# Second attention: value products as a job of a ring of four PSUM banks, and chunks of turned weights given out anew

## The diff under test

The value products of a unit become one job ("pv") of the ring, emptied by ScalarE; the ring gets the bank that `out_acc` had, and so four. The three semaphore counts of the value products go over to the ring's own. Of the chunks (head, chunk) VectorE empties (0, 3), (1, 0) and (1, 2) in place of (0, 2), (1, 1) and (1, 3); chunks (0, 3) and (1, 3) are the short ones, of one tile. The output projection of the first batch moves from step U + 2 to step U + 1. The products that warm TensorE up ahead of the stage go to a score bank.

```diff
-    SLOTS, BANKS, QPAIRS = 4, 3, 4
+    SLOTS, BANKS, QPAIRS = 4, 4, 4
...
-    extra[U + 2].append(("y", 0))
+    extra[U + 1].append(("y", 0))
...
-        pv = [("pv", s - 2, t) for t in range(NT)] if s >= 2 else []
+        pv = [("pv", s - 2)] if s >= 2 else []
...
-    order = lead_in + [j for todo in steps for j in todo if j[0] in ("t", "v", "k", "q", "y")]
+    order = lead_in + [j for todo in steps for j in todo if j[0] in ("t", "v", "k", "q", "pv", "y")]
 
     def emptier(j):
         if j[0] == "t":
-            return "dve" if j[2:] in ((0, 2), (1, 1), (1, 3)) else "act"
-        return "act" if j[0] == "k" else "dve"
+            return "dve" if j[2:] in ((0, 3), (1, 0), (1, 2)) else "act"
+        return "act" if j[0] in ("k", "pv") else "dve"
...
-        out_acc = ps("out_acc", [P, BANK])
...
-                        pe.wait_ge(s_out, U * b + QT * p + q + 1)
+                        wait_emptied(pe, ("pv", U * b + QT * p + q))
...
+                elif j[0] == "pv":
+                    _, d = j
+                    b, p, q = unit(d)
+                    wait_emptied(pe, ("t", d, 1, NC - 2))
+                    wait_emptied(pe, ("t", d, 1, NC - 1))
+                    wait_emptied(pe, ("v", b, p // (HP // 2), NT - 1))
+                    for t in range(NT):
+                        r = KT[t][1]
+                        for i in range(2):
+                            h = 2 * p + i
+                            mm = nc.tensor.matmul(bk_[DH * i:DH * (i + 1), 0:P], v[0:r, t, h * DH:(h + 1) * DH],
+                                                  eT[d % 2][i][0:r, t, :], start=(t == 0), stop=(t == NT - 1),
+                                                  skip_group_check=True)
...
-            def pv(d, t):
-                b, p, q = unit(d)
-                if t == 0:
-                    if d:
-
-                        pe.wait_ge(s_out, d)
...
-            keep_warm(nc, out_acc[:, :], sh.wv1[0][:, 0:P], sh.ctx16[0][0][:, 0:BANK], 6)
+            keep_warm(nc, score[:, 2 * BANK:3 * BANK], sh.wv1[0][:, 0:P], sh.ctx16[0][0][:, 0:BANK], 6)
...
             def copy_turned(j):
                 act.wait_ge(s_filled, jobs.filled(j))
                 if j[1] >= 2:
-                    act.wait_ge(s_pv, j[1] - 1)
+
+                    act.wait_ge(s_filled, jobs.filled(("pv", j[1] - 2)))
...
             def copy_out(d):
                 b, p, q = unit(d)
-                act.wait_ge(s_pv, d + 1)
+                act.wait_ge(s_filled, jobs.filled(("pv", d)))
                 if b:
 
                     act.wait_ge(s_filled, jobs.filled(("y", b - 1)))
-                nc.scalar.activation(outT[:, p, q * P:(q + 1) * P], out_acc[:, 0:P], ACT.Copy).then_inc(s_out, 1)
+                nc.scalar.activation(outT[:, p, q * P:(q + 1) * P], bank[jobs.bank(("pv", d))][:, 0:P],
+                                     ACT.Copy).then_inc(s_emptied["act"], 1)
...
-                    if j[0] == "pv" and j[2] == NT - 1 and s <= UNITS:
+                    if j[0] == "pv":
                         copy_out(j[1])
```

More of the change, by code:

```diff
@@ L1340, in cross_attention_1 @@
         s_norm = sem("weights_normalised")
-        s_pv = sem("pv_done")
-        s_out = sem("outT_ready")
         s_last = sem("last_projection_filled")
@@ L1489, in _ @@
                 for j in todo:
-                    if j[0] in ("t", "v", "k", "q", "y"):
+                    if j[0] in ("scores", "project"):
+                        {"scores": scores, "project": project_last}[j[0]](*j[1:])
+                    else:
                         job(j)
-                    else:
-                        {"scores": scores, "pv": pv, "project": project_last}[j[0]](*j[1:])
         def turned(j):
@@ L1565, in _ @@
                     exp(s, 1)
-            copy_out(UNITS - 1)
             bring_table(nc, sh, ACT.Sqrt)
@@ L1651, in empty @@
                     if b:
-                        dve.wait_ge(s_pv, U // 2 * (half + 1))
+                        dve.wait_ge(s_filled, jobs.filled(("pv", U // 2 * (half + 1) - 1)))
                     r = KT[t][1]
@@ L1657, in empty @@
                     if j[1] >= 2:
-                        dve.wait_ge(s_pv, j[1] - 1)
+                        dve.wait_ge(s_filled, jobs.filled(("pv", j[1] - 2)))
                     dst, src = turned(j)
@@ L1712, in _ @@
                         reciprocal(2 * s - 1)
-                    if j[0] in "tvqy" and emptier(j) == "dve":
+                    if j[0] in ("t", "v", "q", "y") and emptier(j) == "dve":
                         empty(j)
```

## What the kernel has to compute

```python
def _L1_xattn_ref(x, context, mask, Wq, Wkv, Wout, bout):
    kv = context @ Wkv
    k, v = jnp.split(kv, 2, axis=-1)
    q = x @ Wq
    q, k, v = (_split_heads(q), _split_heads(k), _split_heads(v))
    dots = jnp.einsum('bhnd,bhmd->bhnm', q, k) * SCALE
    dots = dots - (1.0 - mask.astype(jnp.float32))[:, None, :, None] * MASK_NEG
    attn = jax.nn.softmax(dots, axis=-1)
    out = jnp.einsum('bhnm,bhmd->bhnd', attn, v)
    b, h, n, d = out.shape
    out = out.transpose(0, 2, 1, 3).reshape(b, n, h * d)
    return out @ Wout + bout
```

## Where the time went without the edit

| | us |
|---|---|
| median of 3 runs (lowest to highest) | 691.68 (690.99 to 691.99) |
| the profiled execution's own time | 693.25 |
| its span on the slowest core | 691.5 |
| spans of the 8 cores | 684.8 to 691.5 |
| TensorE busy (share of the span) | 620.8 (90%) |
| ScalarE busy | 458.0 (66%) |
| VectorE busy | 457.5 (66%) |
| GpSimd busy | 292.6 (42%) |

### Profiler output for the unedited kernel

One profiled execution on the slowest core, in us unless ns is written; L12 is line 12 of the kernel. 1 busy time (PEld: TensorE's weight loads), 2 busy tenths in 40 slices (PEclk: granted clock), 3 DMA queues, 4 the chain that ended last, 5 costly groups with the idle time before them and its releaser, 6 DMA issues. The chain is left out here.

```text
span 691.5 us, 15435 instructions; the slowest of 8 cores (684.8 to 691.5 us)
## 1 busy us (share of the span) xinstructions
PE 620.8 (90%) x5582; PEld 361.2 (52%) x5582; DVE 457.5 (66%) x1084; ACT 458.0 (66%) x1302; POOL 292.6 (42%) x437
## 2 busy tenths in 40 slices
PE   5579999999999797799999999999999999998777
PEld 3334332442222353366666666666666666767535
DVE  3378999888888555566666666666566666565356
ACT  2279999899999753565656565656356566666324
POOL 2002224234446100646463636365575757533304
PEclk9999999999999999999999999999999999999879
DMA  6225840000000001000000001000000000000000
GB/s 104 78 62 115 255 97 1 1 3 1 1 1 1 2 1 35 1 2 1 1 2 1 1 2 31 3 1 2 1 1 6 16 21 2 1 2 1 1 1 16
DMA packets 25729, 15.21 MB, mean 22 GB/s; under 512 B 14387, under 2 KB 23477, under 8 KB 25526
## 3 DMA queue, kind: packets, MB, share of 16 engines
q1 hardware_dynamic: 25654, 14.22, 8.4%
HBM read 10.67 MB, written 0.26 MB: 16 GB/s over the span
## 5 line engine op out<-in xcount | busy, mean ns | idle before, releaser
L791 ACT ACTIVATE a_e<-a_score,a_neg_max 128x256 f32<-128x256 f32 (+1 forms) x416 | 188.9, 614 | 19.3 <-DVE a_neg_max L886 19.2
L1684 DVE TENSOR_SCALAR_CACHE_REDUCE a_e<-a_score,mask_fill 128x577 f32<-128x577 f32 (+1 forms) x128 | 131.7, 1047 | 52.4 <-PE a_score L1450 52.4
L1629 POOL TENSOR_SCALAR a_e<-a_e,a_recip 128x1601 f32<-128x1601 f32 x64 | 102.0, 1604 | 149.9 <-DVE a_recip L1696 149.9
L886 DVE TENSOR_REDUCE a_neg_max<-a_score 128x2 f32<-128x512 f32 (+1 forms) x208 | 136.8, 682 | 36.9 <-PE a_score L688 36.0
L791 ACT ACTIVATION_READ_ACCUMULATOR a_e<-a_score,a_neg_max 128x1 f32 (+1 forms) x416 | 130.7, 348 | 0.0
L1428 PE MATMUL a_bank<-ident,a_e 128*128 128x128 f32 (+1 forms) x832 | 112.0, 280 | 19.0 <-DVE a_eT L1660 11.1
L1532 ACT ACTIVATE a_eT<-a_bank 128x512 f32<-128x512 f32 (+1 forms) x160 | 79.3, 531 | 73.8 <-PE a_bank L1428 73.8
L1428 PEld LDWEIGHTS a_bank<-ident,a_e 128*128 128x128 f32 (+1 forms) x832 | 89.9, 140 | 35.7 <-DVE a_eT L1660 17.7
L1539 ACT ACTIVATE a_e<-a_e,a_least 128x1601 f32<-128x1601 f32 x64 | 103.5, 1621 | 1.6 <-DVE a_least L1691 1.6
L1467 PE MATMUL a_out_acc<-a_eT,v 128*64 128x128 f32 (+1 forms) x1664 | 98.0, 274 | 0.6 <-ACT a_eT L1532 0.6
L1467 PEld LDWEIGHTS a_out_acc<-a_eT,v 128*64 128x64 f32 (+1 forms) x1664 | 90.2, 137 | 13.7 <-issue 13.5
(11 more groups left out here) (219 smaller groups left out, 670.2 us busy)
## 6 DMA issues: line engine op xcount, KB each, us to landing
a_k_op<-a_k_parts SPq DMA_DIRECT2D x28, 100.1 KB, 2.2
a_mask_i<-in_mask_BxSxS_ik SPq DMA_DIRECT2D x2, 1089.0 KB, 11.3
a_mask_i<-in_mask_BxSxS_ik SPq DMA_DIRECT2D x2, 512.0 KB, 7.1
a_ctx_rows<-in_ctx SPq DMA_DIRECT2D x2, 512.0 KB
a_wkv_in<-in_L_xattn_Wkv SPq DMA_DIRECT2D x1, 1024.0 KB
a_ctx_rows<-in_ctx SPq DMA_DIRECT2D x2, 256.0 KB, 4.0
a_wq_in<-in_L_xattn_Wq SPq DMA_DIRECT2D x1, 512.0 KB
a_w_e_in<-in_L_ffn_ew SPq DMA_DIRECT2D x1, 512.0 KB
```

The source lines that it names most:

```text
L791: ex = nc.scalar.activation(e[n % SLOTS][0:r, i, :], score[w % SCORES][0:r, i % 2, :], ACT.Exp, bias=neg_max[n % SLOTS][0:r, i:i + 1], acc ...
L886: nc.vector.tensor_reduce(neg_max[n % SLOTS][0:r, w % 2 * 2:w % 2 * 2 + 2], score[w % SCORES][0:r, :, :], AX.X, ALU.max, negate=True).then ...
L1629: nc.gpsimd.tensor_scalar(x, x, recip[u % SLOTS][:, 0:1], 1.0, ALU.mult, ALU.mult).then_inc(s_norm, 1)
L1684: nc.vector.tensor_scalar(e[u % SLOTS][:, w], taken(i, half), sh.mask_fill[:, b * QT + q:b * QT + q + 1], None, ALU.add, ALU.min, accum_ou ...
```

## On the chip

The edit saved 4.3% of the run time.

The changed kernel takes 661.62 us (median of 4 runs, 660.79 to 662.06) against 691.42 us (690.99 to 691.99) of the kernel before in the same comparison: a ratio of 0.9567, 95% interval 0.9551 to 0.9584, 29.8 us less. The profiled execution has spans of 655.6 to 660.3 us on the eight cores, where before they were 684.8 to 691.5 us.

What follows compares the result with a forecast made beforehand. TensorE was taken to bound the second attention. Saving 0.83 us in each of 31 units gives 26 us; 3 us given back leaves 23 us, so 669 us, range 661 to 680 us.

Steps and rivals of the forecast that it cites:

- the two stops of TensorE in the turning of weights: Second attention: TensorE waits for ScalarE, then VectorE (0.37 and 0.67 us in one turning); 28.7 us in 31 units.
- The value products in the ring cost nothing: Ring of the second attention: it should not wait for the value bank, four jobs ahead of the turning.
- TensorE as the bound: Second attention: TensorE sets the time, busy 47.7 us of 50, against 32 for VectorE and 31 for ScalarE.
- What takes the stops away: In the turning, giving chunk (0, 2) to ScalarE and adding a bank saves 0.83 us per unit.
- 0.1 us of waiting kept in each unit: In each turning about 0.1 us of waiting stays; ScalarE frees the third bank at 2.40 us, TensorE wants it at 2.35.
- 3 us given back for short units and for the projection moved ahead: 3 us off the gain: normalising comes close in units without keys, and the moved projection waits for the last copy.
- 0.93 us a unit: Weight loads of the second attention: waits of 11.0 and 17.7 us, 28.7 us in 31 units, 0.93 us each.
- The strongest way to slower, a granted clock of 0.90: Second attention: clock falls from 1.00 to 0.90, costing 37 us, ending at 706 us; slower in all 0.04.
- The loop through exponentials and normalising: Second attention: this loop has room and takes no more time than before the change.

## Looking back

### Why the prediction came out as it did

The forecast was 669 us, in a range of 661 to 680 us, by the two stops of TensorE in the turning of weights. The time was 661.62 us: the mechanism was right, the size 7 us too small, and the time is inside the range by only 0.6 us.

**The main cause.** In the second attention TensorE sets the time, and while it turned the weights of a unit it stopped twice for a free bank: after 13 of 26 tiles for one that ScalarE empties (in all 32 units), after 17 for one that VectorE empties (in 28). With both parts of the change the 26 tiles run without a stop in 3.09 us, the turning takes 3.03 us up to the next score product instead of 4.09 us, and the stage shrinks from 383.4 to 353.7 us, 29.8 us of 29.8.

**Two parts, two stops.** With only the old sharing put back into the changed kernel it took 676.7 us. With the new sharing alone in the kernel before it took 678.3 us. The kernel before took 691.8 us on that chip, so these are gains of 15.1 and 13.5 us, 28.6 us together, where the whole change gave 29.8 us. Each part removes a stop of its own. With four banks and the old sharing the wait for ScalarE went and 17.5 us of waiting for VectorE stayed. With three banks and the new sharing the wait for VectorE went and 11.3 us of waiting for ScalarE stayed. In the stage alone, on core 0, each gave 13.6 us, 27.2 us of 29.8 together, so some 2.6 us came only with both. A part of that can be named: with three banks and the new sharing a second, tiny stop of 0.06 us was left in the turning that was read tile by tile, 1.9 us over 32 units if all are alike (an estimate). The rest is open.

**The value products in the ring cost nothing: right.** The forecast had no wait for the bank that their copy empties. With the changed kernel's ring cut to three banks, value products still in it, it took 676.5 us, and TensorE never waited for that copy. From there the fourth bank alone leads to 661.6 us.

**TensorE as the bound: right.** It was busy for 47.7 us of 50, with VectorE at 32 and ScalarE at 31; after, it is busy for 50.00 us of 50 and each of the others for 30 to 36.

**What takes the stops away: right.** VectorE reaches its first chunk only after it has taken the second score half. With the old sharing its copy released TensorE 2.95 us after the first turning, with three banks and with four alike. One more bank moves four more tiles, 0.45 us, ahead of that moment; in these runs only giving the chunk to ScalarE, which is free earlier, took it off the path. The Trainium skill (Perfetto Trace Analysis, Identifying Performance Opportunities, Optimization Strategy) says that a gap which repeats on the engine that should be saturated can mean too little SBUF or PSUM for the next tile. That held for one of the two gaps here; the other went with no memory added, by a change of the engine that copies.

**0.1 us of waiting kept in each unit: wrong, the first mis-sized term.** It rested on 0.57 us for a whole chunk on ScalarE, which would free the third bank at 2.40 us when TensorE wants it at 2.35. After the change three copies in a row took 1.58 us, 0.53 us each, so the bank was free at 2.28 us (449.92 - 447.64) and wanted at 2.37 us (21 tiles at 0.113 us). No stop shows. That is 3 us over 31 units. An estimate from the Trainium skill (VectorE: DVE Perf Modes, The TRN2 errata), 172 cycles and 512 elements at 1.2 GHz, gives 0.57 us for such a copy out of PSUM; the trace has 0.60 us for one that stands alone and 0.53 us from start to start in a row, and for a ring the latter counts.

**3 us given back for short units and for the projection moved ahead: wrong, the second mis-sized term.** The last units have no key products, and TensorE waits there for GpSimd's normalising. It already did so before: 2.4 us in 4 waits, all in the last four units. After, it is 3.0 us in 5 waits, of which 2.1 us stand in the last four units and 0.96 us in the first unit. So these waits grew by 0.6 us, and not in the short units. The projection moved ahead starts directly behind the query products, with no wait:

```profile
457.03 0.49 PE L1405 MATMUL a_bank<-xnT,wq 128*128 128x256 f16 x3
457.25 3.65 PEld L1392 LDWEIGHTS a_bank<-w_out,a_outT 128*128 128x128 f32 x32
457.35 3.74 PE L1392 MATMUL a_bank<-w_out,a_outT 128*128 128x128 f32 x32
```

In its old place ScalarE stood idle for 7.04 us, until the projection was done, before it could copy the output of the next unit. Behind that copy came a key copy, for which TensorE then stopped (kernel before, core 0):

```profile
490.58 0.28 ACT L1548 ACTIVATE a_outT<-a_out_acc 128x128 f32<-128x128 f32 x1 [7.04 <-PE a_bank L1395]
...
491.40 1.67 PE L1428 MATMUL a_bank<-ident,a_e 128*128 128x128 f32 x13 [0.35 <-ACT a_k_in L1524]
```

The stop is also there with the new sharing alone (0.35 us, projection in its old place), and in none of the three kernels with the projection moved ahead. So the move took a stop away rather than adding one, though it wasn't run by itself. By the code, the old place would tie the ring of four in a knot: that copy waits for the projection, and a key projection that stands ahead of it waits for the bank that the copy empties. This wasn't tried.

**The rest of the sum.** 0.93 us a unit came from the waits of the weight loads, 28.7 us in all. That was a good figure for the whole: the stage lost 29.8 us. For a single turning it is low: with the new sharing alone the waits showed 0.35 us and the turning was 0.50 us longer. There 0.36 us is the stop itself, 0.05 us the longer interval right after it and 0.06 us the tiny second stop, 0.47 us in all; no row of waits shows the last two.

**The strongest way to slower, a granted clock of 0.90: it didn't come.** The clock stays at 1.00 in every window of 50 us from 312 to 612 us. The loop through exponentials and normalising, which was judged to have room, had it: away from the first and last units no turning waits for GpSimd, whose own waiting for the reciprocals of the softmax sums fell from 149.9 to 125.2 us.

### What to carry to other kernels

Where a ring of buffers is emptied by two engines, write down for each job when the filling engine wants the buffer and when its emptying engine can come to it, in the order in which that engine does its other work. In this kernel a stop set by an engine that comes late was cured by giving it a later job, and a stop set by a buffer used again too soon by one more buffer; neither cured the other. A bank kept for one user that fills and empties it once in a step was worth more in the ring here. By the code that holds only if its emptying doesn't wait for something that stands behind it in the ring; no run tried the other case.

### What the runs showed of the hardware

- TensorE was busy for 200.00 of 200 us (350 to 550 us) on all eight cores at once, at a granted clock of 1.00, its upper level of 2.4 GHz. Filling its gaps brought no lower clock; in the kernel before it was busy for 190.15 us of the same window at the same clock. The Trainium skill (TensorE: Matmul & The Clock Gate, Seeing it yourself) tells of a current limit that takes a die to 13/16 of the clock once three of its cores run dense matmuls, and of 1.95 GHz as the figure to budget with. This stage, with its mix of f16 and f32 products of 64 and 128 rows and f32 turnings, doesn't show it, and the measurement decides.
- f32 turnings of 128 x 128 start 0.113 us apart ((3.09 - 0.27) / 25, with 0.27 us for one), though each is listed with 0.27 us. Six copies of whole chunks cost the emptying engines 0.53 us (ScalarE) and 0.68 us (VectorE) each, so 24 tiles in 2.7 us need both engines: by an estimate from these rows ScalarE alone would take 6 x 0.53 = 3.2 us for them.
